# Summing four of 49 destination blocks with accumulating gathers instead of matrix products

## The edit

Blocks 45 to 48 are no longer multiplied. The scaled rows are also stored in fp32 to a table in DRAM, `hs_rows`, one store of a block at a time from a ring of five buffers; ScalarE now writes that fp32 row block and VectorE copies it to the first bf16 part. During the block stage GpSimd gathers from the table: for each of the four blocks 64 indirect DMAs of up to 128 rows (the own row first, then the slots of the list), each adding to an accumulator in SBUF; slots past a node's degree have an index out of bounds and are skipped. Eight such DMAs stand in each of the first 32 steps. The four gathered blocks are put into the sequence of steps after the blocks 33, 35, 37 and 39; a gathered step has only its products with `mix_w`, and the step after it finishes two blocks. The steps from 32 on are unrolled. The filler rows are no longer written when block 45 is finished, but at the start of the experts stage, eight DMAs of 128 rows on two queues.

```diff
+GATHERED = 4
+DENSE = BLOCKS - GATHERED
+GATHER_AFTER = (33, 35, 37, 39)
+PER_STEP = 8
+HS_RING = 5
...
+    hs_rows = nc.dram_tensor("hs_rows", (PADDED, D), F32, kind="Internal").ap()
...
                 def rest(b):
                     n = b % SEVENTH
-                    dve.wait_ge(s_hi, b + 1)
+                    hs = hs_buf[:, b % HS_RING, :]
+                    dve.wait_ge(s_hs, b + 1)
+                    dve.tensor_copy(parts[:, b, 0, :], hs).then_inc(s_hi, 1)
                     if b % 2 == 1:
                         wait(dve, s_low_even, (b - SEVENTH) // 2 + 1)
-                    dve.scalar_tensor_tensor(out=rest_buf[:, n, :], in0=x_all[:, b, :], scalar=dinv[:, b:b + 1],
-                                             in1=parts[:, b, 0, :], op0=ALU.mult, op1=ALU.subtract
-                                             ).then_inc(s_rest, 1)
+                    dve.wait_ge(s_hi, b + 1)
+                    dve.tensor_tensor(rest_buf[:, n, :], hs, parts[:, b, 0, :], ALU.subtract).then_inc(s_rest, 1)
...
+                def gather_rows():
+                    beyond = inside[:, 0:GATHERED, :]
+                    shape = [P, GATHERED, SLOTS]
...
+                    dve.tensor_tensor(beyond, deg_m[:, DENSE:BLOCKS].unsqueeze(2).to_broadcast(shape),
+                                      iota_k[:].unsqueeze(1).to_broadcast(shape), ALU.is_le).then_inc(s_glist, 1)
+                    dve.wait_ge(s_glist, 1)
+                    dve.scalar_tensor_tensor(out=glist[:], in0=beyond, scalar=NOWHERE, in1=ell[:, DENSE:BLOCKS, :],
+                                             op0=ALU.mult, op1=ALU.add)
...
+                def store_rows(b):
+                    sp.wait_ge(s_hs, b + 1)
+                    sp.dma_start(hs_rows[b * P:(b + 1) * P, :], hs_buf[:, b % HS_RING, :]
+                                 ).then_inc(s_tab[b % HS_RING], 16)
...
                 def first_part(b):
                     act.wait_ge(s_kept, b + 1)
-                    wait(act, s_rest, b if b >= 6 * SEVENTH else b - 1)
-                    act.activation(parts[:, b, 0, :], x_all[:, b, :], ACT.Copy, scale=dinv[:, b:b + 1]
-                                   ).then_inc(s_hi, 1)
+                    wait(act, s_rest, b - HS_RING + 1)
+                    wait(act, s_tab[b % HS_RING], 16 * (b // HS_RING))
+                    act.activation(hs_buf[:, b % HS_RING, :], x_all[:, b, :], ACT.Copy, scale=dinv[:, b:b + 1]
+                                   ).then_inc(s_hs, 1)
...
+        def finished_in(s, r):
+            if not isinstance(s, int):
+                return [(s - 1, 1 - r)]
+            if s == 0 or gathers(s):
+                return []
+            return [(e, e % 2) for e in ((s - 2, s - 1) if gathers(s - 1) else (s - 1,))]
...
-                if isinstance(b, int) and b == FILL_AT:
-                    sp.wait_ge(s_fillat, 1)
-                    for e in range(EXPERTS):
-                        to = sp.value_load(fill_i[0:1, e:e + 1], min_val=0, max_val=EXPERTS * REGION - FILL_ROWS)
-                        sp.dma_start(x_rows[bass.ds(to, FILL_ROWS), :].rearrange("(a p) n -> p a n", p=P),
-                                     filler.unsqueeze(1).to_broadcast([P, FILL_ROWS // P, ROW])
-                                     ).then_inc(s_filled, 16)
...
+            def add_rows(n):
+                k, j = n // GATHERED, n % GATHERED
+                slot = MAX_DEG if k == 0 else k - 1
+                if k > 0:
+                    pool.wait_ge(s_acc[j], 16 * k)
+                    passed(pool)
+                pool.indirect_dma_start(
+                    out=acc[:, j, :], in_=hs_rows[:, :], out_offset=None,
+                    in_offset=bass.IndirectOffsetOnAxis(ap=glist[:, j, slot:slot + 1], axis=0),
+                    bounds_check=PADDED - 1, oob_is_err=False,
+                    compute_op=ALU.bypass if k == 0 else ALU.add).then_inc(s_acc[j], 16)
...
+            for s in range(BLOCKS + 1):
+                if multiplies(s):
+                    for n in range(added, min(added + PER_STEP, GATHERED * SLOTS)):
+                        add_rows(n)
+                    added += PER_STEP
+                for e, re in finished_in(s, s % 2):
+                    scatter(e, re)
...
+                if len(ends) == 2:
+                    first, second = ends
+                    residual(*first)
+                    unit(d + 1, 4)
+                    normal(*first)
+                    unit(d + 1, 5)
+                    residual(*second)
+                    choose(*first)
+                    normal(*second)
+                    unit(d + 1, 6)
+                    slots(*first)
+                    unit(d + 1, 7)
+                    unit(d + 2, 0)
+                    choose(*second)
+                    unit(d + 2, 1)
+                    slots(*second)
+                    for u in range(2, 4):
+                        unit(d + 2, u)
+                    return
...
             def body(s, r):
-                b, rb = s - 1, 1 - r
-                mine = is_block(b)
-                if is_block(s):
+                if gathers(s):
+                    mixed(s, r).then_inc(s_ah, 1)
+                    return
...
+        def fill(eng, n):
+            to = eng.value_load(per_i[0:1, 2, n:n + 1], min_val=0, max_val=EXPERTS * REGION - P)
+            eng.dma_start(x_rows[bass.ds(to, P), :], filled).then_inc(s_filled, 16)
```

More of the change, by code:

```diff
@@ L103, in gps_layer @@
         g_region = sb("g_region", [P, BLOCKS * D])
-        lists = sb("lists", [P, 2, BLOCKS, NODE_PAIRS], BF16)
+        lists = sb("lists", [P, 2, DENSE, NODE_PAIRS], BF16)
+        glist = sb("glist", [P, GATHERED, SLOTS], I32)
         io = sb("io", [P, 8 * D])
@@ L742, in gps_layer @@
         s_rest = sem("s_rest")
+        s_hs = sem("s_hs")
+        s_tab = [sem(f"s_tab{n}") for n in range(HS_RING)]
+        s_glist = sem("s_glist")
         s_mid = sem("s_mid")
@@ L925, in _ @@
                 split_lists(6)
+                gather_rows()
                 keep_lists(6)
@@ L947, in _ @@
             def _(sp):
-                for b in range(SPLIT - 1, BLOCKS):
-                    spill(sp, s_spilled, b, b % 4)
+                def store_rows(b):
+                    sp.wait_ge(s_hs, b + 1)
+                    sp.dma_start(hs_rows[b * P:(b + 1) * P, :], hs_buf[:, b % HS_RING, :]
+                                 ).then_inc(s_tab[b % HS_RING], 16)
+                for c in range(7):
+                    for n in range(SEVENTH):
+                        if n < PROJECT[c]:
+                            b = FIRST_OF[c] + n
+                            spill(sp, s_spilled, b - 1, (b - 1) % 4)
+                            if b == BLOCKS - 1:
+                                spill(sp, s_spilled, b, b % 4)
+                        store_rows(c * SEVENTH + n)
+                for n in range(HS_RING):
+                    sp.wait_ge(s_tab[n], 16 * len(range(n, BLOCKS, HS_RING)))
                 for r in range(2):
@@ L1017, in _ @@
                 pe.wait_ge(s_totalt, 1)
-                pe.matmul(ps_ptr[:, 0:BLOCKS], before_p, deg[:], start=True, stop=False)
-                pe.matmul(ps_ptr[:, 0:BLOCKS], total_t, before[0:BLOCKS, 0:BLOCKS], start=False, stop=True)
+                for which, lo, hi in ((before_p, 0, DENSE), (before[:], DENSE, BLOCKS)):
+                    pe.matmul(ps_ptr[:, lo:hi], which, deg[:, lo:hi], start=True, stop=False)
+                    pe.matmul(ps_ptr[:, lo:hi], total_t, before[0:BLOCKS, lo:hi], start=False, stop=True)
                 pe.matmul(ps_ptr[:, NODE_PAIRS:NODE_PAIRS + BLOCKS], ident_p, deg[:], start=True,
@@ L1027, in stack @@
                     for j in range(2):
-                        for n in range(SEVENTH):
+                        for n in range(min(SEVENTH, DENSE - c * SEVENTH)):
                             for h in range(2):
@@ L1097, in _ @@
                             "(t e) -> e t", e=P), allow_slow_non_contiguous=True).then_inc(g_idx, 16)
+                    sp.wait_ge(g_add, ALL_GROUPS * BLOCKS)
+                    with sp.Fori(0, BLOCKS) as b:
+                        sp.dma_start(hs_rows[bass.ds(b * P, P), :], row(x_all[:, bass.ds(b, 1), :])
+                                     ).then_inc(g_rows, 16)
+                    sp.wait_ge(g_rows, BLOCKS * 16)
             @block.gpsimd
@@ L1191, in gps_layer @@
         s_put = [sem(f"s_put{r}") for r in range(2)]
+        s_acc = [sem(f"s_acc{j}") for j in range(GATHERED)]
         ps_ring = [psum[0], psum[1], psum[2], psum[7]]
@@ L1200, in gps_layer @@
         FREE = [-(-(UNIT * (u + 1)) // BANK_PAIRS) for u in range(UNITS)]
+        SEQ = []
+        for d in range(DENSE):
+            SEQ.append(d)
+            if d in GATHER_AFTER:
+                SEQ.append(DENSE + GATHER_AFTER.index(d))
+        assert len(SEQ) == BLOCKS and SEQ[-1] < DENSE
+        FIRST_STATIC = GATHER_AFTER[0] // 2 * 2
         def over_steps(eng, body):
```

(161 more changed lines are left out.)

93 lines of the change are left out of this document (52 added, 41 removed).

## The computation

```python
xn = layernorm(x)
src, dst = edges + self loops
dinv = rsqrt(deg)                                  # in-degree with the self loop
h = xn @ W
gnn = segment_sum(h[src] * (dinv[src] * dinv[dst])[:, None], dst) + b
x = x + prelu(gnn) + linear_attention(xn)
x = x + moe(layernorm(x))                          # 8 experts, top 2, weights by softmax
```

## Baseline

| what | before |
| --- | --- |
| device time, median of 3 (lowest to highest) | 1723.94 us (1722.68 to 1724.01) |
| the profiled execution's own time / its span | 1723.85 us / 1722.3 us |
| PE, DVE, ACT, POOL busy over the span | 92%, 62%, 40%, 23% |
| lists stage, 172 to 215 us: PE / DVE / POOL busy of 43 us | 15.2 / 41.7 / 32.9 us |
| lists stage, 215 to 258 us: PE / DVE / POOL busy of 43 us | 10.0 / 32.7 / 22.6 us |
| block stage, 400 to 1150 us: PE / DVE / POOL busy of 750 us | 750.0 / 509.6 / 90.8 us, granted clock 1.00 |
| end of block stage, 1250 to 1300 us: PE busy of 50 us | 37.0 us, granted clock 0.88 |
| one turn (L1447) and one set of logits (L1454) in the chain | 0.22 us and 0.35 us |
| last scatter in the chain, from 1301.55 us to its landing | 6.78 us |

### Profiler output for the unedited kernel

The page is one execution under the profiler, slowest core; times in us unless marked ns, Lnnn a source line. Parts: engine busy times, 40 slices in busy tenths (PEclk is TensorE's granted clock), DMA queues, the critical chain, the costliest instruction groups (busy, mean ns, idle before and its releaser), DMA issues.

```text
span 1722.3 us, 46098 instructions
## 1 busy us (share of the span) xinstructions
PE 1587.5 (92%) x14953; PEld 1419.4 (82%) x14954; DVE 1072.4 (62%) x2979; ACT 692.9 (40%) x1736; POOL 389.3 (23%) x358
## 2 busy tenths in 40 slices
PE   5997329999999999999999999999985999999996
PEld 3786318888888888888888888888875999999996
DVE  6673976666666666666666666666633454545453
ACT  3545624333333344333333333333412444444442
POOL 3213750111111111111111111111011444444443
PEclk9998658999999999999999999999997999999998
DMA  8111004100011010100000000001272444444441
GB/s 249 46 40 59 19 23 147 32 31 31 31 34 34 31 34 31 35 32 31 31 31 31 31 31 31 31 34 34 60 216 46 72 69 71 71 66 68 70 73 26
DMA packets 84807, 92.85 MB, mean 54 GB/s; under 512 B 11413, under 2 KB 78098, under 8 KB 84614
## 3 DMA queue, kind: packets, MB, share of 16 engines
q1 hardware_dynamic: 60966, 59.43, 12.0%
q0 software_dynamic: 23792, 32.82, 9.8%
HBM read 47.32 MB, written 46.63 MB: 55 GB/s over the span
## 4 chain that ended last, share of the span: by engine, by line
PE 79%; DMA 3%; DVE 1%; SPq 1%; issue 1%; POOL 0%; POOLq 0%; ACT 0%; DVEq 0%
PE psum_all L1471 45%; PE psum_all L1707 10%; PE psum_all L1716 10%; PE psum_all L1428 8%; PE psum_all L1439 3%; DMA out<-kv_region 2%; PE psum_all L1696 1%; PE psum_all L1454 1%; PE psum_all L1447 1%; PE psum_all L1440 1%; DMA out<-io 1%; DVE kv_region L1319 1%; SPq L1242 0%; DMA x_rows<-wk,slot_i 0%; DMA io<-xnt 0%
## 5 line engine op out<-in xcount | busy, mean ns | idle before, releaser
L1471 PE MATMUL psum_all<-r_region,kv_region 128*128 128x256 bf16 x7203 | 914.3, 272 | 0.0
L1471 PEld LDWEIGHTS psum_all<-r_region,kv_region 128*128 128x128 bf16 x7203 | 662.9, 98 | 71.8 <-issue 0.4
L1283 ACT CAST kv_region<-psum_all 128x490 bf16<-128x490 f32 (+1 forms) x637 | 357.7, 563 | 621.1 <-PE psum_all L1428 620.9
L1271 POOL DMA_INDIRECT x_rows<-wk,slot_i x98 | 122.3, 1248 | 925.0 <-DVE slot_i L1393 860.9
L1319 DVE TENSOR_TENSOR kv_region<-iota_lo,lists 128x1024 bf16<-128x1024 bf16 x392 | 270.2, 689 | 20.1 <-PE psum_all L1428 7.0
L1428 PE MATMUL psum_all<-kv_region 128*128 128x98 bf16 x3136 | 250.6, 209 | 8.4 <-DVE kv_region L1319 8.0
L1428 PEld LDWEIGHTS psum_all<-kv_region 128*128 128x128 bf16 x3136 | 212.2, 98 | 24.2 <-DVE kv_region L1319 10.0
L1577 POOL DMA_INDIRECT out<-kv_region x105 | 164.9, 1570 | 246.5 <-DMA out<-kv_region 173.3
L1319 DVE TENSOR_TENSOR kv_region<-iota_key,lists 128x784 bf16<-128x784 bf16 x392 | 219.3, 560 | 0.0
L1707 PE MATMUL psum_all<-kv_region 128*128 128x128 f32 x1680 | 206.9, 277 | 0.0
L1716 PE MATMUL psum_all<-r_region,kv_region 128*128 x840 | 198.5, 379 | 0.0
(11 more groups left out here) (244 smaller groups left out, 1318.2 us busy)
## 6 DMA issues: line engine op xcount, KB each, us to landing
kv_region<-x_rows SPq DMA_DIRECT2D x105, 129.0 KB, 2.1
io<-xnt SPq DMA_DIRECT2D x49, 128.0 KB, 2.1
r_region<-in_x SPq DMA_DIRECT2D x12, 512.0 KB, 4.6
io<-in_x SPq DMA_DIRECT2D x48, 128.0 KB, 2.1
out<-io SPq DMA_DIRECT2D x48, 128.0 KB, 1.7
xnt<-io POOLq DMA_DIRECT2D x42, 128.0 KB, 2.0
x_rows<-kv_region SPq DMA_DIRECT2D x8, 645.0 KB, 7.9
g_region<-in_L_ffn_W SPq DMA_DIRECT2D x8, 512.0 KB, 8.9
```

Of the source, the lines that this page charges most:

```text
L1271: pool.indirect_dma_start(out=x_rows[:, :], in_=x_row[0:n, rb, c, :], in_offset=None, out_offset=bass.IndirectOffsetOnAxis(ap=slot_i[0:n, ...
L1283: act.copy(adj[:, r, :, k * BANK_COLS:k * BANK_COLS + n], ring[:, 0:BLOCKS * BANK_COLS].rearrange("p (i q) -> p i q", q=BANK_COLS)[:, :, 0 ...
L1471: last = pe.matmul(ps_am[r][:, 0:D], adj[:, r, i, :], parts[:, i, j, :], start=(i == 0 and j == 0), stop=(i == BLOCKS - 1 and j == PARTS - 1),
```

## Forecast, written ahead of the run

TensorE, busy without a gap at the full clock, was taken to bound the block stage at 20.82 us a step. Sum: 1724 - 76 - 6 + 2 + 9 + 6 = 1659 us, range 1645 to 1690.

## Measured

Faster: a run takes 3.8% less time than it did.

| | before | after |
| --- | --- | --- |
| device time, median (lowest to highest) | 1723.97 us (1722.68 to 1724.26) | 1657.97 us (1656.60 to 1658.45) |
| ratio, 95% interval | | 0.9617 (0.9601 to 0.9634) |
| profiled execution: span | 1722.3 us | 1656.3 us |
| PE, DVE, ACT, POOL busy over the span | 92%, 62%, 40%, 23% | 91%, 63%, 40%, 48% |

A forecast was written before the change was run, and what follows sets the result against it.

The forecast's parts named there:

- 76 us: Block stage: each of four gathered blocks takes 19.1 us off TensorE's chain, 76 us in all.
- 6 us of stalls: Block stage: four steps that finish two blocks load VectorE more; 1.5 us of stalls each, 6 us added.
- The gathers: Block stage, GpSimd: eight gathers and two scatters take some 18 us a step, fitting under 20.8 us.
- The feared case: Block stage: accumulating DMAs no faster than 3.9 us each, 32 steps grow 13 us each, about 2080 us; chance of slower 0.11.
- The landing: Block stage: an accumulating DMA lands within about 6.3 us of issue; two links of each chain take 16 us, which fits.
- The lists stage: Stage before the blocks, VectorE nearly full: a changed pass, a copy and a wait per block add 9 us.
- 0.2 us times 49: Lists stage: extra VectorE time per block over 49 blocks; less some idle time, plus 1 us for the index list, 9 us.
- 6 us back at the last block: End of block stage: with the filler gone, the last block's late start and slow first products return about 6 us.
- 2 us to be lost: Filler's new place at the experts' start: costs 2 us, partly beside the plan and the last scatter.

## Afterwards

### Why the prediction came out right, and which terms were off

**The main cause.** The kernel went from 1724.0 to 1658.0 us because TensorE bounds the block stage without a gap, and the change takes four blocks' products and count matrices off it: from block 1 to the last block the chain went from 978.5 to 907.4 us, 71.1 us less, while a full step stayed at 20.82 us to the hundredth. The prediction had 76 us less 6 us of stalls, 70. Its parts held nearly: a gathered block was to leave 1.7 us of work and 1.5 us of stall on the chain; 3.0 us were measured (12.0 us for four). About 1.0 us of these is TensorE waiting for VectorE's residual pass, which stands behind six one-hot passes, so the stall was put a little too high.

**The gathers.** The prediction said that GpSimd would need 18 of 20.82 us a step and so cost nothing. Measured: 18.3 us, with a wait of 2.55 us for other work left. With 252 of the 256 gathers taken out the chain from block 1 to the last block was the same, 907.44 against 907.43 us. The feared case was one gather per 3.9 us, the pace of the experts' accumulating DMAs. It did not come: here a new one follows every 1.86 us, and in the steady steps (400 to 960 us) only 14 of 209 gathers came right behind a landing, none of them later than the usual 0.30 us. The landing was overestimated: 6.3 us were worked out from the pace of the experts, and the median measured is 3.5 us; only gathers ahead of 300 us, before and in the first step, needed more than 6.3. That the margin is real, and small, was shown by doubling the rate: with 16 gathers a step GpSimd needs 33.9 us a round and the kernel took 1834 us in one run.

**The lists stage, the mis-sized term.** In the stage ahead of the blocks VectorE used to make the rest behind the first bf16 part in one pass per block; now it copies the fp32 rows to that part and then subtracts. The prediction put 9 us on the stage: 0.44 us for the subtraction, 0.25 for the copy and 0.1 for a wait, against 0.59 for the old pass. It was 14.4 us, measured as the late start of block 1. (Of these, 1.5 us were there before the stage began and 0.7 came in the first step, both within what single executions differ by.) An edit of these passes alone gives it again: with the first part written by ScalarE and the rest in one pass as before, and no gathers or stores in either kernel, the block stage's first products came at 264.17 instead of 278.54 us, and the kernel took 1643.5 instead of 1657.3 us. The step that failed is the sum "0.2 us times 49". The old pass was priced by its mean, 0.59 us, which holds the stretched ones. The copy was priced by an estimate, and the subtraction by the mean of another pass that is rarely stretched; both prices are close to what the new passes take undisturbed. In the trace after, the copy has a median of 0.289 us and a mean of 0.421, the subtraction 0.426 and 0.526; together the means are 0.95 us against 0.57, 0.38 us a block. The wait was 0.06 us a block instead of 0.1. The timeline shows what runs beside a stretched one (VectorE and GpSimd, start us, us):

```profile
220.53 0.42 DVE L850 TENSOR_TENSOR g_region<-g_region,r_region 128x256 f32<-128x256 f32 x1
220.88 1.30 DVE L846 CAST r_region<-g_region 128x256 bf16<-128x256 f32 x1
...
221.33 0.69 POOL L968 TENSOR_TENSOR r_region<-g_region,r_region 128x256 bf16<-128x256 f32 x1
...
222.21 0.43 DVE L850 TENSOR_TENSOR g_region<-g_region,r_region 128x256 f32<-128x256 f32 x1
```

The copy of 1.30 us spans the whole of GpSimd's own subtraction and ends just behind it, and the same pairing is there at 237.07 and 247.98 us. Of the 49 copies seven take 0.73 us or more, and they are the only ones that overlap such a subtraction of GpSimd by more than 0.02 us; the other 42 take 0.42 us or less. Of VectorE's 49 subtractions eleven take 0.82 to 0.94 us, all beside one of GpSimd's; two more meet one and keep their 0.42 us, and there it is GpSimd's pass that takes 0.94 us instead of 0.68. In the same stretch indirect DMAs of GpSimd (223.44 to 224.59 us) run beside a copy of 0.29 us that keeps its time. This agrees with the Trainium skill, GPSIMD Engine Reference, section Specifications: GpSimd shares its access to SBUF with VectorE and contends with VectorE instructions that run in a two-port mode or read two SBUF inputs. VectorE's subtraction reads two; in which mode the copies run no trace here shows. That the shared access is the cause was argued from this coincidence and not tested by a run of its own.

**The filler.** The prediction expected 6 us back at the last block, for the store and loads that had waited behind 5 MB of filler, and it was 7.0: 4.6 us of late start and 2.4 us in the block, where the granted clock had been 0.76 behind the wait (1269.5 to 1279 us), in part the lower of its two levels (1.2 and 2.4 GHz), and is 1.00 without it. With the filler alone moved the kernel before took 1717.4 us instead of 1721.7 on the same chip. It expected 2 us to be lost where the filler now stands, between the last block's logits and the experts' first transposes. In that single-edit kernel 1.7 us were lost, but in the changed kernel that stretch became 2.0 us shorter, though it now ends with a write of the filler that lands about 1.6 us behind the last scatter (1243.24 against 1241.6 us). The step that failed is one that the prediction did not have: it did not ask which block is scattered last. Block 48, with 106 rows, moved to the middle of the sequence, and a block of 128 rows took its place at the end. With 106 rows scattered there instead, in the changed kernel, the stretch was 3.0 us longer again.

So the total is within about 1 us of the forecast because errors cancelled. The lists stage came out 5.4 us longer than forecast; the block stage came out 1.1 us shorter, the last block 1.0, the stretch of the filler 4.0 and the experts stage 0.3.

### What to carry to other kernels

Where one engine bounds a stage without a gap and another idles, work that is moved pays for itself in full if it fits in the slack of every step, not in that of the whole: add up the instructions of the engine that takes it over per step and compare with the step. Here eight gathers and two scatters took 18.3 of 20.82 us and cost nothing; sixteen made a round of 33.9 us, with the scatters in order behind them, and the kernel 176 us longer. Price passes that are added by the mean of what such passes take in that stretch, not by what one takes undisturbed: here a copy took 0.29 us in the median and 0.42 in the mean. And when the sequence of blocks is changed, look at which block is now last. Its odd size is paid in full only there: in the middle of the changed kernel the two scatters of the short block took 2.11 and 1.55 us and landed after up to 8.9 us, and the step they fall in was 0.2 us longer.

### What was not expected of the hardware

A scatter of 106 rows is slower than one of 128. In the kernel before GpSimd spends 1.55 us on each of the last two and they land after up to 6.8 us; undisturbed ones of 128 rows take 0.96 us there, and the median landing of all scatters is 2.9 us. In the kernel with the filler alone moved the last of 106 rows landed after 9.3 us. The traces also show more packets: two scatters of 106 rows are 480 packets with 0.22 MB in all, two of 128 rows 96 packets with 0.26 MB (1299 to 1309 us in the kernel before, 1234 to 1244 us in the changed one). This agrees in direction with the Trainium skill, DMA: Bandwidth & Descriptors, section Why a DMA increments its semaphore by 16 and not by 1: a DMA is spread over the largest number of engines up to 16 that divides the slowest dimension of both its access patterns. By that rule 128 rows go to 16 engines and 106 rows to 2, an estimate; no run here shows how many engines took part.

Gathers into SBUF that accumulate, with up to 128 rows of 1 KB, cost GpSimd 1.56 us and 0.30 us to the next, and landed after 3.5 us in the median. The 14 between 271.5 and 300 us, beside the loads of the experts' weights (272 GB/s in that time), needed 6.4 to 7.7 us; none of those after 300 us needed more than 4.5.
